# Attention and feed-forward kernel: value products of a step between the third scores and the last third of the woven work

## The edit

In each step the value products of the chunk before are issued right behind the scores of head 2 and ahead of place 2 of the woven work. They stood behind the scores of head 3. Nothing else is changed: the same instructions with the same waits; the orders of the other engines are as they were.

```diff
                     woven_steps(b, steps, s, 1)
                     piece()
                     score_columns(b, g, c, 2)
-                    woven_steps(b, steps, s, 2)
-                    piece()
-                    score_columns(b, g, c, 3)
                     if c >= 1:
                         weigh_values(n, c - 1)
                     elif n >= 1:
                         weigh_values(n - 1, KC - 1)
+                    woven_steps(b, steps, s, 2)
+                    piece()
+                    score_columns(b, g, c, 3)
                     piece()
```

## The program it belongs to

```python
def _L0_xattn_ref(x_query, x_context, Wq, Wkv, Wp, bp, ln_g, ln_b):
    q = (x_query @ Wq).reshape(B, Nq, H, D).transpose(0, 2, 1, 3)
    kv = (x_context @ Wkv).reshape(B, Nc, 2, H, D)
    k = kv[:, :, 0].transpose(0, 2, 1, 3)
    v = kv[:, :, 1].transpose(0, 2, 1, 3)
    q = layernorm(q, ln_g, ln_b)
    k = layernorm(k, ln_g, ln_b)
    q = q * SCALE
    attn = jnp.einsum('bhqd,bhkd->bhqk', q, k)
    attn = jax.nn.softmax(attn, axis=-1)
    out = jnp.einsum('bhqk,bhkd->bhqd', attn, v)
    out = out.transpose(0, 2, 1, 3).reshape(B, Nq, H * D)
    return out @ Wp + bp

x = x + _L0_xattn_ref(_layernorm(x, axis=-1), ctx_1024, ...)   # 16 x 512 x 256, context 16 x 1601 x 256
x = x + _L0_ffn_ref(_layernorm(x, axis=-1), ...)               # rank 64, width 1024, gelu
x = x + _L1_xattn_ref(_layernorm(x, axis=-1), ctx_1024, ctx_1024, mask, ...)   # one head of width 16
x = x + _L1_ffn_ref(_layernorm(x, axis=-1), ...)               # 64 experts, soft dispatch: the second stage
```

## Baseline

| what | value |
|---|---|
| median of 3 runs | 6287.79 us |
| profiled execution, its own time | 6278.05 us |
| its span in the trace | 6276.2 us |
| TensorE busy | 5735.7 us, 91% |
| VectorE busy | 3654.9 us, 58% |
| ScalarE busy | 3261.4 us, 52% |
| mean of one exponential (L1170) | 601 ns, x3328 |
| mean of one score product (L877, first form) | 388 ns, x2496 |
| mean of one row piece (L855, first form) | 347 ns, x3072 |
| mean of one maximum (L1342) | 569 ns, x4096 |
| first stage, 260 to 4370 us: TensorE busy | 3765.04 of 4110.00 us |
| the same stretch: granted clock | 0.97 |
| 2062.4 to 2068 us: granted clock | 0.70 |

### One profiled run, no edit

The page is one execution under the profiler, slowest core; times in us unless marked ns, Lnnn a source line. Parts: engine busy times, 40 slices in busy tenths (PEclk is TensorE's granted clock), DMA queues, the critical chain, the costliest instruction groups (busy, mean ns, idle before and its releaser), DMA issues. The chain is left out here.

```text
span 6276.2 us, 94770 instructions
## 1 busy us (share of the span) xinstructions
PE 5735.7 (91%) x36221; PEld 2993.1 (48%) x36221; DVE 3654.9 (58%) x7067; ACT 3261.4 (52%) x6257; POOL 2352.0 (37%) x2634
## 2 busy tenths in 40 slices
PE   5998989999899899999989999996799999988999
PEld 2332333333233333333323333332688888877888
DVE  5665665656656566565665656662666666642333
ACT  2666666666666666666666666663222222323331
POOL 5334626356273553735527355341222222220000
PEclk7999999999999999999999999997899999999999
DMA  5243241432414324143242432302466666666553
GB/s 110 71 73 65 67 84 51 80 72 63 83 56 81 72 62 80 54 83 75 62 76 58 83 75 58 75 15 80 142 213 210 214 210 204 219 222 242 195 201 121
DMA packets 436291, 683.77 MB, mean 109 GB/s; under 512 B 63392, under 2 KB 336944, under 8 KB 433536
## 3 DMA queue, kind: packets, MB, share of 16 engines
q1 hardware_dynamic: 326016, 568.64, 34.9%
q10 hardware_dynamic: 109824, 109.07, 5.2%
HBM read 458.39 MB, written 218.39 MB: 108 GB/s over the span
## 5 line engine op out<-in xcount | busy, mean ns | idle before, releaser
L1342 DVE TENSOR_REDUCE mx<-psum 128x1 f32<-128x401 f32 x4096 | 2166.1, 569 | 1508.5 <-PE psum L855 1502.9
L1170 ACT ACTIVATE phi<-psum 128x512 f32<-128x512 f32 (+1 forms) x3328 | 1894.0, 601 | 895.8 <-PE psum L877 888.4
L855 PE MATMUL psum<-xT 96*128 96x401 bf16 x3072 | 1022.2, 347 | 68.3 <-DMA xT<-q_planes 31.9
L877 PE MATMUL psum<-xT 99*128 99x512 bf16 (+1 forms) x2496 | 968.9, 388 | 56.2 <-ACT phi L1170 52.7
L888 PE MATMUL psum<-phi,vaug 128*17 128x512 f32 x6656 | 898.3, 612 | 0.0
L855 PEld LDWEIGHTS psum<-xT 96*128 96x128 bf16 x3072 | 303.6, 99 | 1038.5 <-DVE mx L1342 696.1
L1661 POOL TENSOR_TENSOR disp<-disp,rz 128x2048 f32<-128x2048 f32 x64 | 294.5, 4601 | 906.5 <-DVE rz L1890 906.5
L1694 PE MATMUL psum<-disp,xnb 128*128 128x128 f32 x4096 | 493.6, 279 | 53.7 <-DMA xnb<-xn_scratch 34.7
L1679 PE MATMUL psum<-phi,xT 128*128 128x128 f32 x4096 | 512.2, 280 | 14.9 <-DMA xT<-xnT_scratch 9.2
L1679 PEld LDWEIGHTS psum<-phi,xT 128*128 128x128 f32 x4096 | 480.2, 193 | 62.6 <-issue 46.9
L1694 PEld LDWEIGHTS psum<-disp,xnb 128*128 128x128 f32 x4096 | 478.1, 195 | 62.5 <-DMA xnb<-xn_scratch 34.4
(11 more groups left out here) (213 smaller groups left out, 8125.5 us busy)
## 6 DMA issues: line engine op xcount, KB each, us to landing
xnb<-xn_scratch SPq DMA_DIRECT2D x256, 512.0 KB, 3.7
xT<-k_planes SPq DMA_DIRECT2D x384, 200.1 KB, 8.7
logit_scratch<-disp ACTq DMA_DIRECT2D x64, 1024.0 KB, 5.0
xT<-logit_scratch SPq DMA_DIRECT2D x32, 2048.0 KB, 7.8
k_planes<-pl SPq DMA_DIRECT2D x96, 384.0 KB, 3.3
y_scratch<-ysb ACTq DMA_DIRECT2D x128, 256.0 KB, 5.0
vaug<-v_scratch SPq DMA_DIRECT2D x64, 442.0 KB, 3.7
v_scratch<-vst SPq DMA_DIRECT2D x48, 544.0 KB, 3.1
```

The costliest lines, as they stand in the source:

```text
L855: mm(to[:, 0:PW], qst[g][0:NP, j, t * P:(t + 1) * P], kst[g][0:NP, j, k0:k0 + PW], start=True, stop=True).then_inc(m_full, 1)
L877: mm(bank[S_BANK[n % 2]][0:m, :], kst[g][0:NR, j, c * P:c * P + m], qst[g][0:NR, j, :], start=True, stop=True).then_inc(s_full, 1)
L1170: fn(probs[0:m, 4 * (k % 2) + j, :], bank[S_BANK[j % 2]][0:m, :], ACT.Exp, scale=float(HD) ** 0.5).then_inc(s_exp, 1)
L1342: v.tensor_reduce(mx[:, n % 2, u // 4, u % 4:u % 4 + 1], bank[HOMES[r][0]][:, 0:PW], AX.X, ALU.max).then_inc(m_free, 1)
```

## Forecast, written ahead of the run

The prediction took the first stage as bound by TensorE's program order. Its terms, -57 for covered waits, -15 for the clock and +12 for exponentials, summed to -60 us: 6228 us, range 6185 to 6285 us.

## Timing with the edit

The edit saved 0.62% of the run time.

| | before | after |
|---|---|---|
| median | 6290.51 us (5 runs, 6285.67 to 6306.5) | 6255.44 us (5 runs, 6251.39 to 6264.68) |
| profiled execution | 6278.05 us | 6251.39 us |
| woven loop, first to last exponential | 164.28 to 4280.91 us | 164.10 to 4252.45 us |
| TensorE busy in it | 3800.56 of 4116.63 us | 3789.85 of 4088.35 us |
| TensorE idle in it (the difference) | 316.1 us | 298.5 us |

The ratio after to before is 0.9938, with an interval of 0.9926 to 0.9951: 35 us, or 0.6%, faster. The woven loop alone is 28.3 us shorter in the profiled executions.

The account below looks back on a forecast made before the run.

Parts of the forecast that it names:

- The largest term: Woven products at place 2: a filler of 1.05 us covers nearly all of 64.7 us of waits, about 57 us saved.
- The waits for exponentials: At the scores: these waits, 56.4 us before, move from scores 3 to scores 1 and grow by 12 us.
- what was given back: Between scores 3 and the next scores 1: less work to bridge ScalarE's exponentials, costing 12 us of longer waits.
- the terms on waits: On TensorE: 57 us of waits covered at place 2, against 12 us more waiting for exponentials.
- the clock: Behind the 1.15 us wait at place 2: fewer falls of TensorE's granted clock, worth 15 us.
- The risk that was named: Scores 1: ScalarE behind at place 2 in a third of 832 steps, 125 us more waiting, time about 6340 us.

Follow-up runs that it names:

- the second trace of the same kernel: The whole change run again unaltered, against the kernel before on the same chip: 6260.16 us against 6293.13, ratio 0.9949.

## Afterwards

### Why the prediction was right in its mechanism and too high in its gain

**The main cause.** A step makes the scores of four heads (scores 0 to 3), with row pieces (products whose maxima VectorE takes) and three places of woven work between them; place 2, the last, stands ahead of scores 3. Five steps of the 52 in each of the 16 batch elements (5, 16, 17, 25 and 45) had a woven product at place 2 that mostly waited 0.7 to 1.1 us for ScalarE or VectorE with TensorE idle: 62.1 us in the loop. The value products, 1.05 us of ready work that stood behind scores 3, now run in that time, and 2.3 us of the waits are left. With the products moved in those five steps alone the kernel took 6209.5 us against 6293.13; moved in the 47 other steps alone it took 6314.95 us. So the gain comes from five steps, and the other 47 give part of it back: the change as it is took 6255.44 us against 6290.51.

**What of the prediction held.** It forecast 6228 us in a range of 6185 to 6285, faster with a chance of 0.76. The largest term, 57 us of waits covered at place 2, measured 60 us. The waits for exponentials were to move from scores 3 to scores 1 of the next step, and they did. Adding up the idle time by step shows the move (columns: steps in which the value products stand early):

| TensorE idle ahead of, us in the loop | none (before) | all | the five | the 47 others |
|---|---|---|---|---|
| the woven products of place 2 in the five steps | 62.1 | 2.3 | 2.3 | 63.2 |
| scores 3 of all steps | 54.4 | 0.4 | 52.4 | 1.4 |
| of these, steps 8, 26, 36, 37, 50 | 46.5 | 0.3 | 45.6 | 0.3 |
| scores 1 of all steps | 6.4 | 94.8 | 10.2 | 90.6 |
| of these, steps 1, 6, 10, 14, 19, 23, 28, 30, 42 | 4.4 | 66.3 | 7.4 | 62.9 |
| the maxima's transpose (waits for VectorE) | 0.0 | 18.5 | 0.0 | 19.5 |
| the transposes of the normalised rows | 67.9 | 53.1 | 67.7 | 53.9 |

Such a new wait, at scores 1 of step 23 after the change, on TensorE:

```profile
2078.72 0.33 PE L855 MATMUL psum<-xT 96*128 96x401 bf16 x1
2080.13 0.39 PE L877 MATMUL psum<-xT 99*128 99x512 bf16 x1 [1.07 <-ACT phi L1170]
```

and what ScalarE did meanwhile (L1162 and L1163 are the woven work of place 2, L1170 the exponentials):

```profile
2078.14 0.78 ACT L1162 ACTIVATE xk<-psum,bcol,gcol 128x512 f32<-128x512 f32 x1 [0.44 <-PE psum L834]
2078.82 0.77 ACT L1163 ACTIVATE pl<-psum,bcol,gcol 128x512 bf16<-128x512 f32 x1
2079.48 2.24 ACT L1170 ACTIVATE phi<-psum 128x512 f32<-128x512 f32 x4
```

ScalarE has two activations of place 2 to make (until 2079.59) before the exponential that frees the score bank. Between scores 3 and scores 1 there were once the value products to bridge that; now TensorE stands for 1.07 us.

**The step that failed: what was given back.** The prediction put all that is given back at 12 us, the growth of the waits for exponentials, and worked that figure out from no row. That term was too small by 22 us: scores 3 lost 54 us of idle time and scores 1 gained 88 us, a growth of 34 us. Of this the profile names 17 us as waits for exponentials (59.6 to 76.5 us). Nearly all of the rest is idle time of at most 0.15 us at a time, mostly about 0.12 us ahead of scores 1, to which it puts no cause. Two more terms were missing from the sum. The first is the transpose of the maxima, a TensorE product that needs VectorE's last maximum of a group. In chunk 10 of the 13 of a group (steps 10, 23, 36, 49) a step has four row pieces in place of five, so the last piece stands ahead of scores 3, and the value products behind it had been the time in which VectorE made the last maximum. With them gone, the transpose waits 18.5 us in all. With the old order in chunk 10 alone nothing of that wait was left in the loop, so its cause is shown. Its removal brought next to nothing, though: a row piece at the head of step 25 waited 9.0 us more again, and scores 3 of step 36 waited 11.7 us again. The second is spread over the row pieces: the idle time ahead of them in the loop rose from 57.0 to 76.9 us, with waits for maxima up from 29.9 to 36.6 us, a new wait of 6.3 us for a VectorE addition and the wait for the transferred query planes up from 8.0 to 17.7 us. In the second trace of the same kernel the planes' wait was 7.2 us and another transfer's wait 15 us longer, so I take the transfers for part of it: time gained ahead of a transfer is waited for there. It was not tried. Ahead of all scores together the idle time rose by 33.5 us, from 56.2 + 49.0 to 76.1 + 62.6 us. Against this stand 14.8 us less at the normalised rows and 15 us less at smaller groups, which the prediction had not counted either. All of it together took the idle time down by 17.6 us, where the terms on waits said 45 us.

**Another term that was mis-sized: the clock.** The prediction put 15 us on fewer falls. At the lower clock the loop spent 187.7 us before, and 174.1 and 194.6 us in two traces after; half of the difference is time, -7 and +3 us. The falls at step 16 did go (37.5 us at the lower level before, none after), and those at step 29 shrank from 58.0 to 23.9 and 30.7 us. But at steps 37 to 39, behind the wait for the transfer of the maxima, the stretches grew from 54.6 to 126 us. The trace after, in one of those steps:

```profile
2152.78 0.33 PE L855 MATMUL psum<-xT 96*128 96x401 bf16 x1
2156.43 0.61 PE L877 MATMUL psum<-qst,xT 99*128 99x512 bf16 x1 [3.31 <-DMA qst<-nT]
...
2160.95 1.91 PE L888 MATMUL psum<-phi,vaug 65*17 65x512 f32 x8
...
2167.70 0.63 PE L877 MATMUL psum<-qst,xT 99*128 99x512 bf16 x1
...
2170.92 0.38 PE L877 MATMUL psum<-qst,xT 99*128 99x512 bf16 x1
```

and the kernel before at the same step of the same batch element:

```profile
2179.89 0.61 PE L877 MATMUL psum<-qst,xT 99*128 99x512 bf16 x1 [4.38 <-DMA qst<-nT]
...
2183.61 0.38 PE L877 MATMUL psum<-qst,xT 99*128 99x512 bf16 x1
```

A score product takes 0.61 or 0.63 us at the lower clock and 0.38 us at the full one. Before, a product 3.7 us behind the end of the wait ran at the full clock again; after, the clock was back some 13 us behind it, though the wait was shorter. The Trainium skill, page "TensorE: Matmul & The Clock Gate", section "HAM oscillation — how this bites in real kernels", tells of a TensorE that waits for a transfer and starts its next tile at the lower clock. The trace agrees with that in both kernels. How long it stays there is what differs. With the old order in steps 38 to 40 alone the stretches were 116 us and the kernel took 6253.24 us, so the order there does not make them. With the products moved in the five steps alone, and these steps as before, the stretches were 92 us. So the 54.6 us of the kernel before, which rest on one trace, may be chance; the cause stays open.

**The sum.** Waits covered, -60; scores' new idle time, +34; pieces, +20; the maxima's transpose, +19; normalised rows, -15; small groups, -15: -17 us, against -17.6 us measured as idle time. Clock: -7 to +3 us. The loop shrank by 28.3 and 16.2 us in the two traces, so some 4 and 6 us stand neither in a wait nor in the clock. The medians fell by 35 and 33 us, more than the traces show; the profiled execution of the kernel before was 12 us below its median, that of the kernel after 4 us.

**The risk that was named** was that scores 1 wait some 0.45 us more in a third of the 832 steps, 125 us in all, which would give 6340 us. In large part it came. TensorE stood idle ahead of scores 1 in 323 of 832 steps, against 36 before, with 0.29 us in the mean of them: 94.8 against 6.4 us. Only 147 of them were longer than 0.15 us. The kernel became faster all the same, because the 54 us ahead of scores 3, which the risk had not set against this, and the 60 us at place 2 went. With the value products moved in the 47 other steps only, the balance without the gain at place 2 is a loss of 22 us.

### What to carry to other kernels

Ready work is a filler, and here it paid in front of the products that wait about as long as it takes; list the waits by step and move the filler in those steps alone. Moved in every step, it also leaves the gaps that it was covering: ask at its old place what other engines did in that time, and count idle times of 0.1 us too when they come in hundreds of steps; look above all at the steps that are not like the rest (here the one with four pieces in place of five). Before counting on a better clock, take more than one trace of each kernel.

### What the runs showed of the hardware

- Falls of the clock did not go with single waits of about 1 us: after 0.61 and 1.15 us in one step it fell in 11 of the 14 batch elements that have both waits, and after 0.19 and 1.15 us, or 0.60 and 0.17 us, in none of 14. Two close waits did not always bring one either: after 1.07 and 0.75 us in one step it fell in none of 14. After a single wait of 1.84 us (step 49 of the kernel before) it fell in 9 of 14.
- After one long wait (3.31 us) TensorE ran at 1.2 GHz for 12.8 us more without standing idle, with the float32 value products at 1.91 in place of 1.05 us; in the kernel before, after a wait of 4.38 us in the same step, for 3.4 us. No run explains it.
